# The order tables of the loop body and of the last body replaced by others, in a 17-body transformer kernel

## Chip, cores and metric

The kernel runs on one core of a Trainium2 chip. The metric is the device time of one execution in microseconds (us). The engines are TensorE (PE; its weight loads are shown apart, as PEld), VectorE (DVE), ScalarE (ACT), GpSimd (POOL) and SyncE (SP); each works through its own queue in order, and they meet only at semaphores.

## What is computed

Sixteen batches of 512 tokens with 128 features go through four residual layers, all in float32 at the interface:

```python
x = L0_attn_a_X                                  # (16, 512, 128)
x = x + _L0_attn_a_ref(_layernorm(x), ...)       # 16 heads of 64, window of 128, relative bias
x = x + _L0_ffn_ref(_layernorm(x), ...)          # 16 experts: gated q, k, v, causal attention, gated output
x = x + _L0_attn_b_ref(_layernorm(x), ...)       # per token: attention over its 16 heads of 8, rope
x = x + _L0_ffn_ref(_layernorm(x), ...)          # the same experts again
```

`_L0_attn_a_ref` adds to the logits a bias that depends on the distance of key and query and on the token. `_L0_ffn_ref` computes for each token a softmax over its gated experts (at least two of 16), projects with every expert's weights, weighs the sum, runs causal attention and projects back expert by expert. `_L0_attn_b_ref` compares the 16 heads of one token with each other.

## The kernel before

The work is cut into stages, and a stage into steps. `Q` and `A` are the first layer (layer norm, projections, logits, output); `R` is the routing of the first expert layer and `F1` its core; `B` is the third layer; `F2` is the second expert layer with its own routing. A body of the program runs one piece of each stage, for different batches (`LAG`, line 607): body `i` has `Q` and `A` of batch `i`, `R` of `i-1`, `F1` of `i-2`, `B` of `i-3` and `F2` of `i-4`. Bodies 0 to 3 are written out since some stages are missing there, bodies 4 to 15 are one hardware loop (`Fori`), and body 16, the tail, does the rest of the last batches in stages named `E1` to `E3` and `G1` to `G3` (expert layers), `R2` and `B1` to `B3`.

A step has parts, each on one engine. Those that the text needs, with the line that issues them:

- `F1.bc.e` and its kin `F2.bc.e`, `R.bc.e`, `G2.bc.e` and so on, one for each expert `e`: PE broadcasts the expert's token weights into bank X3 (L1868), DVE multiplies them with the tokens (L1630), ACT makes the high half in f16 (L1205, out FPT or, for G, QT), POOL the low half (L1145).
- `F1.mm.e`, in three parts of three matmuls each (L1743, out bank_X): the projections q, k and v of expert `e`; the first part waits for POOL's low half of `e`.
- `F2.ob`: the output projection (L1743), a weighing product (DVE L1641, or ACT in the tail), additions on POOL (L1160, L1170, L1176); behind the last of them ACT issues the DMA of `res_z` to the output (L1348).
- `A.ss`, `A.s`, `A.t`, `A.o`: logits (PE L1811), their bias and exponential (DVE L1587, ACT L1296), transposes (PE L1821), values (PE L1832). `A.g` is the bias matmul (PE L1788), which writes one of the banks that `A.ss` uses. `A.pp` is the last projection (PE L1849, DVE L1603).
- `B.ln`: statistics of a layer norm on DVE (L1443, L1447), then POOL (L1105, L1106), then DVE again (L1461). `B.bp`: rotation on POOL (L1121 to L1125). `B.bv`: the values of the third layer times its weights, on POOL, and in the tail for one half on DVE (both L1021).

At the end of each body DVE copies the residuals on (`hand_on`, L1523 to L1539): `res_z<-res_y`, `res_y<-res_x`, `res_x<-res_r`, `res_r<-res_a`. The first copy waits until the output DMA of `res_z` has landed. Only the end of the last copy lets SP load the next batch.

What stands where in each engine's queue is set by the table `ORDER`, one string for each body kind and engine. A letter is one kind of part of one stage (a lane, made by `lane`), and `in_order` takes the lane's next part at each occurrence; a digit repeats. The table thus fixes only how the lanes are interleaved: within a lane the order never changes, and so neither do the operations and their number. Waits are derived from the steps, wherever these stand.

Of the kernel before, what the change touches and what calls it, by code (L numbers as in the profile page):

```python
# [431 lines left out]
def lane(s, n):  # L432
# [98 lines left out]
    "tail": {
        "pe": (
            "a3b2cdbcadcbmancdobdcdabcadpabcdabacbadbcdcbcadbdca2bdbcabc2abcqnf2rfrfrsgegrtug2sturhs2titirisiurns"
            "jursturtkuitsiriutriuirsi2stusit2rurli3stiu2stnusdrtrdudstudabcabcstuadabybdycycavbdwdyacbdxacdbcmda"
            "nabczdabazcbdczbzdAcadaB2bBcBdnabcbaobapc2bcB3fBf2B2nfBeB2gqB2gBnrgr2gsrhst2suriutsrtuirivurswtsutru"
            "sisrt2munjrksiutiri2sisi2utisnutrliuirirtiuds2tuad2btcudanbdrscdabtcustduabcdabacdbycabaydybcncda2dx"
            "bcbdyzcadab2zc2dabzcabcdazbcAvabwcB2fB2feof2pB3g2B2g2B3hBqB2i2Briri3ristrustrsutrsustrtursutrsutrust"
            "srtusrtursurtus2rturtuststustu2iy2xy2z2iz2iAiB5iBiB3iB5iBiB"
        ),
        "dve": (  # L540
            "zpaqaABa3rarsCaDsEaFtaGauavwxaxHIyb2JcbcJbrcJscrsJtuvwJdexJxyJfgh2JrJijrkJlJshJmsnthuoJvwhxJhxyh2J2a"
            "2rasrsatuvwaLx2yaL2aMaKpaqMa2LM2ar2s2atuavwNazx2yaABrOsrOsCtDuEvwb2xbcxyFGcObOcr2s2tHuIvwOxOxOyOJ2cJ"
            "r2s2JtudvwJxJxJyJKpeJqJfghJhijr2ks2tuhvwhJxlxmynoJh2r2Js2h2atuJvwaxaxya2JrsarasatuvwLxaxMyaLaLMaraML"
            "rsMasatuvwax2yNKzbAbBbcOcbCDEOc2FGO2HIdO3JOJ8hJ2hJ5L2MLhMLhM2NPOP2OhPO2PhOPOPh2PO2"
        ),
        "act": (
            "a2mnapa6qaoa2brnd2sde2sdfcesfef2sogsh2s2hnhishshsh3sjhosh2ksh2shnhsa2sa2ouawta3wxavxamanw2xy2axy2aoz"
            "aA2aAanpAboAd2AdAnAeAcqAeAfAorA4dnfesef2s2gsohshstshshsmsnih3shosh2jh2nkh3s2haoa2snsa4uaowa2nwxwa2vw"
            "xlyayax2aoy2atzbA3dpdAd2e2cA2eAf2eAqf2A3gArA4hsh2sBs4hs2hshs3hs4uhwvxw2xywx2y3hzhA3h2AhA2h2AhABl"
        ),  # L550
        "pool": (
            "jga2kha9iahl4ilbcl2hdlecelfl2ce2lfilelcehfe2fla2la2ia4ga3ha2iaja2hmkn2oimhmn2oimn2on2ohl4il3clgbldhc"
            "le2liflecehfcelefle2afialahla5ia2ha5iajmkmn2onmnon2mon2olcl9cel2elfl3emecfmn2onmneocnmneoefn2eof"
        ),
    },
}
# [1426 lines left out]
```

## Time and profile before

| | us |
|---|---|
| median of 3 runs | 3757.9 |
| lowest and highest run | 3750.99 and 3767.24 |
| the execution that was profiled | 3752.07 |
| its span, first to last instruction | 3750.3 |

The span has three stretches: bodies 0 to 3 up to 609.2 us (where DVE makes its last copy of body 3), the twelve loop bodies up to 3277.2 us, and the tail. A body in a window view is counted from one such copy to the next.

### The profile page before, as it was taken

To read this page: it belongs to the slowest core of one execution; us is meant where nothing else is said; L and a number is where in the kernel's file an instruction comes from. 1 tells how busy PE (TensorE), PEld (TensorE's weight loads), DVE (VectorE), ACT (ScalarE), POOL (GpSimd) and SP (SyncE) were. 2 spreads that over 40 slices of the span, in tenths; PEclk is the share of its full clock that TensorE was granted. 3 is DMA by queue.
4 is the path that set the end of the run, shared out by engine and by line. 5 is a ranking of instruction groups with operands and counts; after the bars stand their busy time and mean duration, and the time that the engine had idled before them with its cause. 6 is when DMAs were issued, how large, how long until landed. Compare 5 with 4: busy or idle time off the path is not lost.

```text
span 3750.3 us, 69069 instructions
## 1 busy us (share of the span) xinstructions
PE 3456.2 (92%) x19335; PEld 2014.7 (54%) x19335; DVE 2395.0 (64%) x6663; ACT 2040.5 (54%) x5273; POOL 2007.9 (54%) x1884
## 2 busy tenths in 40 slices
PE   5799999999999999999999999999999999988687
PEld 2675665565645556464555646556564555633233
DVE  2533566766747666675766757576674757688874
ACT  4576565646545465554546555454654546434445
POOL 1001454755647465565746647475564746556565
PEclk8889999999999999999999999999999999999899
DMA  5232132212112021221212112121211212100000
GB/s 166 78 128 88 60 102 65 69 41 85 52 41 85 30 87 50 70 68 41 69 41 85 52 59 84 41 69 41 85 52 44 82 31 96 38 1 1 1 4 9
DMA packets 183266, 223.90 MB, mean 60 GB/s; under 512 B 14873, under 2 KB 163738, under 8 KB 166170
## 3 DMA queue, kind: packets, MB, share of 16 engines
q1 hardware_dynamic: 166002, 214.16, 17.9%
q10 hardware_dynamic: 16808, 4.52, 0.5%
q8 instruction: 182, 2.98, 0.4%
q14 instruction: 274, 2.24, 0.2%
HBM read 145.26 MB, written 73.40 MB: 58 GB/s over the span
## 4 chain that ended last, share of the span: by engine, by line
PE 69%; DVE 13%; issue 6%; POOL 6%; ACT 2%; DMA 2%; DVEq 0%; POOLq 0%; ACTq 0%; SPq 0%
PE bank_X L1743 25%; PE bank_OV L1832 7%; PE bank_S L1743 5%; PE bank_S L1811 5%; PE bank_TP L1821 4%; PE bank_X L1868 4%; PE bank_TP L1849 4%; PE bank_TP L1743 2%; POOL xs L1160 2%; DVE gt L1453 2%; PE bank_X L1907 2%; PE bank_OV L1743 2%; PE bank_X L1893 2%; DVE L L1587 1%; PE bank_S L1788 1%
## 5 line engine op out<-in xcount | busy, mean ns | idle before, releaser
L1743 PE MATMUL bank_X<-FPT,wf 128*128 128x512 f16 x4176 | 1032.6, 387 | 25.6 <-issue 20.9
L1145 POOL TENSOR_TENSOR FPT<-xs,FPT 128x512 f16<-128x512 f32 x464 | 550.1, 1190 | 549.7 <-ACT FPT L1205 548.6
L1743 PEld LDWEIGHTS bank_X<-FPT,wf 128*128 128x128 f16 x4176 | 386.8, 100 | 499.1 <-issue 119.2
L1296 ACT ACTIVATE L<-L,nmx 128x256 f32<-128x256 f32 (+1 forms) x1024 | 479.6, 472 | 199.8 <-DVE nmx L1587 199.7
L1630 DVE TENSOR_TENSOR xs<-bank_X,f_xT 128x512 f32<-128x512 f32 x464 | 320.2, 690 | 381.5 <-PE bank_X L1868 362.5
L1160 POOL TENSOR_TENSOR xs<-xs 128x512 f32<-128x512 f32 x324 | 414.6, 1280 | 273.5 <-DVE xs L1641 247.0
L1205 ACT ACTIVATE FPT<-xs 128x512 f16<-128x512 f32 x464 | 287.6, 626 | 462.5 <-DVE xs L1630 462.4
L1832 PEld LDWEIGHTS bank_OV<-V,PT 128*128 128x128 f32 x3584 | 456.1, 193 | 76.3 <-ACT PT L1205 26.9
L1832 PE MATMUL bank_OV<-V,PT 128*128 128x64 f32 x3584 | 478.5, 275 | 17.4 <-ACT PT L1205 8.1
L1205 ACT ACTIVATE PT<-bank_TP 128x512 f32<-128x512 f32 (+1 forms) x512 | 275.4, 538 | 330.3 <-PE bank_TP L1821 328.5
L1587 DVE CUSTOM_DVE_ANT_0 L<-bank_S,E 128x256 f32<-128x256 f32 (+1 forms) x1024 | 345.8, 387 | 170.2 <-PE bank_S L1811 121.4
L1021 POOL TENSOR_TENSOR W<-att,qkvb 128x1024 f32<-128x1024 f32 x116 | 339.1, 2936 | 151.0 <-ACT att L1359 151.0
L1743 PE MATMUL bank_X<-wf,qv 128*128 128x512 f16 x1392 | 363.0, 381 | 1.5 <-DVE lg L1616 1.0
L1641 DVE TENSOR_TENSOR xs<-bank_X,rw 128x512 f32<-128x512 f32 x416 | 277.4, 684 | 72.5 <-PE bank_X L1743 52.3
L1821 PE MATMUL bank_TP<-ident,L 128*128 128x128 f32 x1792 | 291.0, 279 | 8.9 <-ACT PT L1205 3.0
L1811 PE MATMUL bank_S<-KT,QT 64*128 64x256 f32 (+1 forms) x2048 | 269.8, 380 | 12.4 <-DVE nmx L1587 6.2
L1821 PEld LDWEIGHTS bank_TP<-ident,L 128*128 128x128 f32 x1792 | 212.9, 146 | 81.7 <-issue 30.2
L1205 ACT ACTIVATE G<-bank_S 128x512 f32<-128x512 f32 x256 | 151.6, 594 | 149.6 <-PE bank_S L1788 135.2
L1868 PE MATMUL bank_X<-rwT,select 48*128 48x512 bf16 x464 | 181.3, 391 | 50.0 <-DVE xs L1630 49.6
L1811 PEld LDWEIGHTS bank_S<-KT,QT 64*128 64x128 f32 x2048 | 172.0, 190 | 82.7 <-issue 47.7
L1296 ACT ACTIVATION_READ_ACCUMULATOR L<-L,nmx 128x1 f32 x1024 | 194.3, 190 | 0.0
L1743 PEld LDWEIGHTS bank_X<-wf,qv 128*128 128x128 f16 x1392 | 133.6, 102 | 109.5 <-issue 14.3
(308 smaller groups left out, 5467.4 us busy)
## 6 DMA issues: line engine op xcount, KB each, us to landing
E<-bias_scratch SPq DMA_DIRECT2D x128, 1024.0 KB, 4.8
bias_scratch<-G SPq DMA_DIRECT2D x128, 512.0 KB, 4.5
res_a<-in_L_attn_a_X SPq DMA_DIRECT2D x16, 256.0 KB, 2.9
out<-res_z ACTq DMA_DIRECT2D x13, 256.0 KB, 2.6
bias_scratch<-E SPq DMA_DIRECT2D x2, 1024.0 KB, 6.5
V<-in_L_attn_a_Wq SPq DMA_DIRECT2D x1, 512.0 KB, 4.9
V<-in_L_attn_a_Wk SPq DMA_DIRECT2D x1, 512.0 KB, 6.2
V<-in_L_attn_a_Wv SPq DMA_DIRECT2D x1, 512.0 KB, 7.4
```

Source lines behind the costliest of these rows:

```text
L1021: return engine.tensor_tensor(out=W[:, half * 1024:half * 1024 + 1024].rearrange("p (h d g) -> p h d g", d=DB, g=HB), in0=att[:, half * 12 ...
L1145: v.tensor_tensor(out=xparts[:, e % 4, 1], in0=xs[:, e % 4], in1=xparts[:, e % 4, 0], op=ALU.subtract).then_inc(lo_pool[g].sem, 1)
L1160: v.tensor_tensor(out=to, in0=to, in1=xs[:, part_of(t, q)], op=ALU.add).then_inc(out_adds[g]["pool"].sem, 1)
L1205: return v.activation(dst, src, ACT.Copy, scale=scale)
L1296: i = v.activation(L[:, u % LOGITS, h, lo:], L[:, u % LOGITS, h, lo:], ACT.Exp, bias=nmx[:, u % LOGITS, h:h + 1], scale=-1.0, accum_out=su ...
L1587: i = v.tensor_tensor_reduce(out=L[:, u % LOGITS, h, lo:], in0=bank[n][:, h * 2 * P + lo:(h + 1) * 2 * P], in1=E[:, p // 4, head % 8, lo:] ...
L1630: v.tensor_tensor(out=xs[:, e % 4], in0=filled_bank(bank_of(s))[:, :], in1=f_xT[:, :], op=ALU.mult).then_inc(free[bank_of(s)].sem, 1)
L1743: last = mm(to, w(i), xv(j), start=start and n == 0, stop=stop and n == 2)
L1811: i = mm(into[:, h * 2 * P + lo:(h + 1) * 2 * P], QT[part, head // 2, cols(t)], KT[part, head // 2, max(t - 1, 0) * P:(t + 1) * P], start= ...
L1821: i = trp(to[:, cols(n)], L[:, u % LOGITS, h, cols(c)], ident[:, :])
L1832: i = mm(bank["OV"][:, head % 8 * DQ:(head % 8 + 1) * DQ], PT[:, u % 2, h * len(keys) + n, :], V[:, kt, head * DQ:(head + 1) * DQ], start= ...
L1868: mm(clear(bank_of(s))[:, :], select[:, s[3]:s[3] + 1].to_broadcast([3 * NE, P]), rwT[:, :], start=True, stop=True).then_inc(full[bank_of( ...
```

## The change

Eight strings of `ORDER` are replaced: those of PE, DVE, ACT and POOL in `"loop"` and in `"tail"`. The strings for bodies 0 to 3 are the same in both kernels, and so is all code. One string of the eight:

```diff
     "loop": {
...
         "pool": (
-            "af2ef10bcd2ghih2j2kh3j2kbh3cjhjhkhj2kf3dfdf3bf2cf2dfdf3bfcd2gh2ihj2hkh2j2hkh2j2hkh2j2kf4"
+            "f2ef3af7bcd2gih3j2h3jkjbhkh2j2hkhchj2kf4dfdf3bf2cf2df2df2bcd2ghih2j2hkh2j2h2khj2kh3j2kf4"
         ),
```

VectorE, first instructions of the loop body. L1443 and L1447 are the statistics of `B.ln`; L1630 is the product of `F1.bc.4`:

```order
+L1553 ISA
+L1630 TENSOR_TENSOR xs<-bank_X,f_xT 128x512
 L1443 BN_STATS ln_b<-res_y 128x6 x4
 L917 ISA
 L1447 BN_AGGR ln_b<-ln_b 128x2 x4
-L1627 ISA
-L1553 ISA
-L1630 TENSOR_TENSOR xs<-bank_X,f_xT 128x512
```

The product of expert 4 stands ahead of the statistics of `B.ln`; the one of expert 5 still stands behind them.

ScalarE, last instructions of the loop body, before. The three rows with L1205 are the high halves of `R.bc.1` to `R.bc.3`, L1348 is the output DMA and its wait:

```order
L1205 ACTIVATE FPT<-xs 128x512
L1313 REGISTER_ALU
L1205 ACTIVATE FPT<-xs 128x512
L1313 REGISTER_ALU
L1205 ACTIVATE FPT<-xs 128x512
L1348 ISA
L1348 DMA out<-res_z 128x4x128
```

And after:

```order
L1205 ACTIVATE FPT<-xs 128x512
L1313 REGISTER_ALU
L1205 ACTIVATE FPT<-xs 128x512
L1348 ISA
L1348 DMA out<-res_z 128x4x128
L1313 REGISTER_ALU
L1205 ACTIVATE FPT<-xs 128x512
```

The output DMA stands ahead of the copy of `R.bc.3`, no longer behind it.

VectorE in the tail, before, around the product of `G2.bc.11` (the row with L1630; the one with L1021 is the value product of `B3.bv`):

```order
L1453 TENSOR_TENSOR att<-att,bm 128x256
L1453 TENSOR_TENSOR xs<-xs 128x512
L1454 TENSOR_REDUCE bm<-att 128x16
L1695 RECIPROCAL bm<-bm 128x16
L1021 TENSOR_TENSOR W<-att,qkvb 128x1024
L1453 TENSOR_TENSOR xs<-xs 128x512
L1630 TENSOR_TENSOR QT<-bank_OV,KT 128x512
```

And after:

```order
L1454 TENSOR_REDUCE bm<-att 128x16
L1630 TENSOR_TENSOR QT<-bank_OV,KT 128x512
L1453 TENSOR_TENSOR att<-att,bm 128x256
L1453 TENSOR_TENSOR gt<-gt,rank 128x64
L1454 TENSOR_REDUCE g<-gt 128x4
L1453 TENSOR_TENSOR gt<-gt,g 128x64
L1453 TENSOR_TENSOR gt<-gt 128x64
L1454 TENSOR_REDUCE g<-gt 128x4
L1454 TENSOR_REDUCE bm<-att 128x16
L1695 RECIPROCAL bm<-bm 128x16
L1021 TENSOR_TENSOR W<-att,qkvb 128x1024
```

The expert product stands ahead of the value product instead of behind it.

In words, three places more that the prediction speaks of. At the loop body's start PE before does five parts of `F1.mm`, `F1.bc.4`, two parts, `F1.bc.5`, four parts, `F1.bc.6`, and then the first part of `F1.mm.4`; after, it does four parts, `F1.bc.4`, three parts, `F1.bc.5`, two parts, then the first part of `F1.mm.4`, one part more and `F1.bc.6`. Behind `A.ss.1`, PE before has `A.t.0`, `F1.ob.1.1`, `A.t.1`, `A.g.1.1`, and after `A.t.0`, `F1.ob.1.1`, `A.g.1.1`, `A.o.0`, `A.t.1`. POOL's low half of `F2.bc.15` stood behind the rotation of `B.bp.3` and now stands ahead of it.

## Rows read from the trace of the kernel before

**Rows 1.** First part of the page: busy us, share of span, instructions.

```profile
PE 3456.2 (92%) x19335; PEld 2014.7 (54%) x19335; DVE 2395.0 (64%) x6663; ACT 2040.5 (54%) x5273; POOL 2007.9 (54%) x1884
```

**Rows 2.** Windows: length; PE, PEld, DVE, ACT, POOL busy; PE clock; DMA share, GB/s.

```profile
609.20:3277.20 2668.00, 2552.15 (x14504) 1496.82 (x14503) 1759.38 (x4993) 1452.90 (x3684) 1569.31 (x1440) 0.99 0.19 61
3277.20:3750.30 473.10, 382.85 (x1578) 164.72 (x1576) 343.14 (x670) 219.90 (x615) 288.48 (x274) 0.91 0.01 3
```

**Rows 3.** Waits of PE in the loop: who, for whom, us total, times, longest.

```profile
PE bank_X L1868 <- DVE xs L1630: 36.0, 24, 5.3
PE bank_X L1743 <- issue: 20.9, 11, 2.6
PE bank_S L1788 <- DVE nmx L1587: 14.7, 12, 1.2
...
PE bank_X L1743 <- POOL FPT L1145: 3.2, 12, 0.3
```

**Rows 4.** Waits of DVE in the loop.

```profile
DVE res_z L1523 <- DMA out<-res_z: 33.6, 12, 3.7
...
DVE ln_b L1443 <- issue: 29.0, 11, 2.8
```

**Rows 5.** Timeline over a body boundary: start, us, engine, line, what [idle before].

```profile
1937.11 0.28 DVE L1603 TENSOR_TENSOR res_a<-bank_TP,res_a 128x128 f32<-128x128 f32 x1
1937.23 0.63 ACT L1205 ACTIVATE FPT<-xs 128x512 f16<-128x512 f32 x1 [1.87 <-DVE xs L1630]
1937.38 0.38 ACTq L1348 DMA_DIRECT2D out<-res_z  x1
...
1938.97 3.41 PE L1743 MATMUL bank_X<-FPT,wf 128*128 128x512 f16 x15 [2.50 <-issue]
1939.87 0.43 DVE L1523 COPY res_z<-res_y 128x512 f32<-128x512 f32 x1 [2.48 <-DMA out<-res_z]
...
1941.42 0.43 DVE L1539 COPY res_r<-res_a 128x512 f32<-128x512 f32 x1
...
1942.31 0.39 PE L1868 MATMUL bank_X<-rwT,select 48*128 48x512 bf16 x1
...
1944.47 0.87 DVE L1443 BATCH_NORM_STATS2 ln_b<-res_y 128x6 f32<-128x128 f32 x4 [2.61 <-issue]
...
1945.79 0.69 DVE L1630 TENSOR_TENSOR xs<-bank_X,f_xT 128x512 f32<-128x512 f32 x1
...
1946.54 0.39 PE L1868 MATMUL bank_X<-rwT,select 48*128 48x512 bf16 x1 [2.44 <-DVE xs L1630]
```

**Rows 6.** Timelines of ACT, POOL and PE, each alone, just ahead of that boundary.

```profile
1934.72 0.63 ACT L1205 ACTIVATE FPT<-xs 128x512 f16<-128x512 f32 x1 [0.32 <-DVE xs L1630]
...
1932.15 0.45 POOL L1176 TENSOR_TENSOR res_z<-xs,res_z 128x128 f32<-128x128 f32 x1 [0.18 <-POOL xs L1170]
...
1933.57 0.39 PE L1868 MATMUL bank_X<-rwT,select 48*128 48x512 bf16 x1 [0.32 <-DVE xs L1630]
```

**Rows 7.** Windows at body starts, columns as in rows 2.

```profile
1947.20:1950.60 3.40, 3.40 (x10) 1.22 (x8) 1.61 (x9) 0.63 (x1) 3.22 (x5) 0.50 0.00 0
...
1053.00:1059.60 6.60, 5.66 (x13) 1.75 (x13) 2.74 (x14) 1.26 (x2) 4.76 (x6) 0.50 0.00 0
...
2162.30:2165.60 3.30, 3.30 (x9) 1.12 (x8) 1.28 (x3) 0.00 (x0) 0.00 (x0) 0.50 0.08 25
```

**Rows 8.** Waits of PE in the tail.

```profile
PE bank_S L1743 <- POOL QT L1145: 11.6, 5, 6.5
...
PE bank_X L1868 <- DVE xs L1630: 9.0, 7, 2.2
```

**Rows 9.** Timeline of DVE in the tail; then line 1021 over the span (min/median/max ns).

```profile
3551.29 4.14 DVE L1021 TENSOR_TENSOR W<-att,qkvb 128x1024 f32<-128x1024 f32 x1
...
3556.22 0.69 DVE L1630 TENSOR_TENSOR QT<-bank_OV,KT 128x512 f32<-128x512 f32 x1
...
L1021 DVE TENSOR_TENSOR W<-att,qkvb x12: 1908/2076/4137, 3311.6 to 3627.8; 128x1024 f32<-128x1024 f32 x12
```

More of the change, by code:

```diff
@@ L532 @@
         "pe": (
[L533 to L537, printed above, removed]
@@ L538 @@
-            "srtusrtursurtus2rturtuststustu2iy2xy2z2iz2iAiB5iBiB3iB5iBiB"
+            "abcabacdbdamcdnbabcdcadboacdpbacdbacdbacadbcdbcababadbcdc2abcabcnqf2rferfrsrtgug2sturgsrthsutsritsin"
+            "uirurjkistiti2sururi2si2tstu2tisrultrisri2tinusdutrsdurdtudabcdstsutuabcabcaybycdyavbdwcdaybxadcmbdn"
+            "acbdcdabczazbzdzacdAabcBbBdBacnaodBbacpb2BcaBbc2fB4nf2efB3qB3gnr3g2rghs2tutsrutirusrituvrswitusrturi"
+            "smnjtkisi2uri2tsurtsusiti2utnirlsri3dturstduaustdbudcansbdarctbcudstdaubcdaba2ycdy2bcbdczanbdyacbxda"
@@ L539 @@
+            "cdbacdabzcdzabcdbcazabAbcvBawbc2B2fBof3pBgBegB2gB2gBhB2qiB2i2Briri2risrtusrturstsutrus2rt2ursutrsurt"
+            "usrts2urturstusrtutusrtustustuiyxy3z2i2zizAB7iBiB2i2B4iB2"
         ),
         "dve": (
-            "zpaqaABa3rarsCaDsEaFtaGauavwxaxHIyb2JcbcJbrcJscrsJtuvwJdexJxyJfgh2JrJijrkJlJshJmsnthuoJvwhxJhxyh2J2a"
-            "2rasrsatuvwaLx2yaL2aMaKpaqMa2LM2ar2s2atuavwNazx2yaABrOsrOsCtDuEvwb2xbcxyFGcObOcr2s2tHuIvwOxOxOyOJ2cJ"
-            "r2s2JtudvwJxJxJyJKpeJqJfghJhijr2ks2tuhvwhJxlxmynoJh2r2Js2h2atuJvwaxaxya2JrsarasatuvwLxaxMyaLaLMaraML"
@@ L544 @@
-            "rsMasatuvwax2yNKzbAbBbcOcbCDEOc2FGO2HIdO3JOJ8hJ2hJ5L2MLhMLhM2NPOP2OhPO2PhOPOPh2PO2"
+            "zpaqaABa2rasarCsaDtaEauaFvwa2x2yGHIb2JcbcJbcJrcsrJsJtuJvwxdeJxyfgJ2rishjhkJlmJhrhstunJovwJhJhx2yh2aJ"
+            "a2JrasrstuvwaLx2yaMLaKpaLqaM2LMa3r2s2atuavwNxzxayAaBrsrCstDuEvwO2bx2yFGb2ObcrcOrs2tHuIvwO2x2yOcOJ2cJ"
+            "r2s2JtudvwJxJxJyJKpeJ2qfgh2ijr2Js2ktJulvwxh2mxynohJhJr2s2h2tauJvwaxaxya2JrsarastuavwLaxMLxMyaLMaLraM"
+            "sarasatuvwxaxyNKzAbBcb2ObOCc3DEFGO2HIdO4J7h2J9L2M2L2M2hNhPOPOPh2PO2P2OPhOhPO2"
@@ L545 @@
         ),
         "act": (
[L547 to L549 removed]
+            "amanapa7oa2qbnrd2scd2se3f2sesf2sosgshnhish2sh2sh2shjhohshkh2sh2snsasa3ouawtawawvamawnxax2yxay2ayaoaz"
+            "A3anpaA2obA3ndedeA3qcdoAdrA4nfe2f3s3gsohshts3h2smnih2s3hohjh3nhkh2shshaoa2sansa3uowawxayawnxwaxa2vxy"
@@ L550 @@
+            "a2yoyaztAbA2dpAded2e2AcfA2feAf2qA3gArA2lA2h2shs3hs8h2s2Bs2huhvw2x2yw2xyxy2h2zA2hAhAhAhAhAhAlB"
         ),
         "pool": (
-            "jga2kha9iahl4ilbcl2hdlecelfl2ce2lfilelcehfe2fla2la2ia4ga3ha2iaja2hmkn2oimhmn2oimn2on2ohl4il3clgbldhc"
-            "le2liflecehfcelefle2afialahla5ia2ha5iajmkmn2onmnon2mon2olcl9cel2elfl3emecfmn2onmneocnmneoefn2eof"
+            "jga2haka7ia2hl5ilblhdcl2celefle2clfice2lefelfhal2a3ia3ga2ha4iajahkamimhn2on2omimn2on2ohl4ilcl3gbldhc"
+            "lelelife2fche2cl2fe2faialahla4ia3ha5iajmkmn2omn2on2mon2olcl12cl2e2lfe2fmcnmnoe2nmnocfmneneon2fo"
```

16 lines of the change are left out of this document (8 added, 8 removed).

## Prediction

> **What bounds the kernel now.** I read the page's busy shares first: PE is busy 92% of the span, DVE 64%, ACT and POOL 54% [rows 1]. So PE's queue is the path, and since the change neither adds nor removes an instruction, all it can win is time in which PE stands still or runs slowly. Then I cut the span into its stretches [rows 2]: the loop's twelve bodies take 2668.0 us with PE busy for 2552.2, so PE idles 115.9 us there, 9.7 a body; the tail takes 473.1 us with PE busy for 382.9, so it idles 90.3. The reader is to see that the tail is the looser stretch by far (19% idle against 4%), but that whatever happens in the loop counts twelve times. The first 609.2 us belong to bodies 0 to 3, whose tables are not touched although the words of the change speak of them too; I leave them at zero.
>
> Next, the waits of PE in the loop by what ended them [rows 3]. The largest is a broadcast that waits for DVE's expert product: 36.0 us in 24 waits, the longest 5.3. Half of the 24 are the short one of 0.32 us ahead of `R.bc.2` [rows 6], 12 x 0.32 = 3.8 us; the other twelve, 32.2 us together, are `F1.bc.5`, the second broadcast of each body. Then come 20.9 us of "issue" in 11 waits, PE's own way round the loop's branch, and 14.7 us ahead of `A.g.1.1`.
>
> The timeline over one boundary shows why `F1.bc.5` waits [rows 5]. DVE ends its last work at 1937.39, but its first residual copy waits 2.48 us for the output DMA, which ACT issued only at 1937.38. The DMA stands behind ACT's copy of `R.bc.3`, and this waited for PE and DVE. The four copies end at 1941.85, DVE needs 2.61 us round the branch, does the statistics of `B.ln` (1944.47 to 1945.79, 1.32 us), and only then the product of `F1.bc.4`, though PE had made that bank at 1942.31 + 0.39 = 1942.7. PE stood from 1944.1 until 1946.54. So the chain of the boundary is DMA, four copies, branch, statistics, product. Over the loop the DMA costs DVE 33.6 us and the branch 29.0 [rows 4].
>
> **Part 1: the DMA ahead of `R.bc.3`.** ACT could issue it as soon as it has dispatched the copy of `R.bc.2`. At this boundary that copy starts at 1934.72 [rows 6]; the DMA followed the start of the copy ahead of it by 0.15 us [rows 5], so it would go at 1934.87. Its other condition, POOL's last addition to `res_z`, is met at 1932.15 + 0.45 = 1932.60 [rows 6]. It is 2.5 us earlier and lands, 2.5 us after its issue as now, at 1937.36, while DVE's last work ends at 1937.39. So the whole wait goes, 2.48 us here and 33.6 us over twelve boundaries on DVE, if the flight of the DMA stays as it is. What is late next on DVE is its own last work; SP's next load moves forward with the copies. Queued behind the DMA's wait on ACT is now the copy of `R.bc.3`; with the wait met 2.3 us before, it delays nobody.
>
> **Part 2: the product of `F1.bc.4` ahead of the statistics.** It saves another 1.32 us on the same chain. Together the product would start at 1945.79 - 2.48 - 1.32 = 1941.99. PE fills the bank, after four parts instead of five, at 1938.97 + 4 x 0.65 + 0.39 = 1941.96 (a part of three matmuls is 3 x 0.216 us: fifteen take 3.41 with the last one's 0.38 [rows 5]). The product is done at 1942.7. PE comes to `F1.bc.5` at 1938.97 + 7 x 0.65 + 0.32 = 1943.8, so it doesn't wait, with 1.1 us to spare. What is next: `F1.mm.4` two parts and a broadcast earlier, at 1938.97 + 9 x 0.65 + 2 x 0.32 = 1945.5; its low half needs ACT (0.63 us) and POOL (1.15 us) behind the product, 1942.7 + 1.8 = 1944.5 with some 0.3 for the semaphores, so it is in time. The statistics now lie between the products 4 and 5: product 5 would start at about 1944.2 and end at 1944.9, and `F1.bc.6` comes at 1938.97 + 11 x 0.65 + 0.64 = 1946.8. POOL's part of `B.ln` goes behind four or more low halves and is needed late.
>
> PE's wait at `F1.bc.5` is then 32.2 us less what stays where PE itself came early round the branch. In four of twelve bodies that gap of PE is below 1.1 us instead of some 2.5, and there the same sum leaves about 0.5 us each, 2 us in all. **Term 1: -30 us.**
>
> **Part 3: the clock behind the wait.** Behind the longest waits, 5.2 and 5.3 us, the granted clock is at its lower level, 0.50 (1.2 GHz), for 6.6 us, and behind the wait at 1946.54 for 3.4 us; at 2162.30, where PE had stood only the 2.5 us of its own branch, it is 0.50 too [rows 7]. At that level a matmul takes twice as long, so the loss is half of PE's busy time in the stretch: 2.8 us for the long kind, 1.7 for the short. The long kind follows `F1.bc.5` in four bodies, the short kind in three, in four others it follows the branch alone. What the wait caused should go with it: 4 x 2.8 = 11.2 us. For the three, an equal gap at the branch is left, which was followed by the lower clock in four bodies and not in these three; I take 2 of 3 x 1.7 = 5.1 us. **Term 2: -13 us**, between 0 and -16.
>
> The Trainium skill (TensorE: Matmul & The Clock Gate, Part 1, "What's actually happening" and the notes under it) says that the monitor of the clock runs free of the program, so that where a drop falls varies from run to run. By this rule the drops would not be tied to the waits that I take away; the rival on the clock, below, is that case.
>
> **Part 4: inside the loop body.** Two places are plain. `A.g.1.1` waits for a bank that DVE frees with `A.s.2` [rows 3]. DVE's order ahead of `A.s.2` is the same, and PE now has one `A.t`, two transposes of 0.11 us, less to do before it: +0.22 x 12 = +2.6 us. The wait of PE for POOL's low half, 3.2 us in 12 [rows 3], is `F2.mm.15`; the half now stands ahead of a rotation instead of behind it, so the wait goes: -3.2. For the rest of the body, nearly every step has moved a place or two. The chains are short against the distances (a product 0.7, a copy 0.6, a low half 1.2 us against several parts of 0.65), so most stay hidden. Bounds: all of PE's other idle time in the body apart from the branch, 115.9 - 32.2 - 20.9 = 62.8 us, less what is between short instructions anyhow, or as much again if new waits come. I take **term 3: -1 us**, within +/-15.
>
> **Part 5: the tail.** The largest wait is 6.5 us for POOL's low half [rows 8]. It is `G2.mm.11`, whose product stood on DVE behind the value product, which took 4.14 us [rows 9], and now stands ahead of it, while PE comes to it some 2.7 us later (three parts, a broadcast and a transpose). That wait goes, but PE only meets the next one earlier (others for products and rotations stand close behind), so I credit half, 3 us. At the tail's start the boundary is like the others: the DMA wait goes, and `E1.bc.5`, which waited 2.2 us at the longest [rows 8], comes a part earlier: 1.6 us. The other waits are drawn anew. **Term 4: -5 us**, between -20 and +15, since of 90 us idle a fifth either way is about what two or three waits like the largest make up.
>
> First what the row shows: the same DVE instruction on L1021 takes 1.91 to 4.14 us [rows 9], and the planner's list (`parts`) counts it as 1.25. The Trainium skill (GPSIMD Engine Reference, Specifications) says that POOL shares its ways into SBUF with VectorE and that the two contend when the vector instruction has two inputs there, as this one has. By that rule a table fitted with fixed durations can't know where its own products will be slow, and term 4 would be as likely above zero as below; by the row alone it would be -5.
>
> **Sum.** -30 - 13 - 1 - 5 = -49 us. Made against the profiled execution, 3752.1 us (span 3750.3 and 1.8 around it), it gives 3703. The median of the runs shown is 5.8 us above that execution, which would give 3709; I put the time between, at **3706 us**, 1.4% below the median.
>
> **Rivals.**
> - *The clock stays low.* The gap at the branch remains, and each boundary keeps one stretch at the lower level. For it: four bodies with that gap alone show it [rows 7]. Against: three with the same gap don't. Now the stretches behind a boundary cost 4 x 2.8 + 7 x 1.7 = 23.1 us, then 12 x 1.7 = 20.4, so term 2 is -3 and the sum -39: 3716 us. Chance 0.15.
> - *The wait moves on.* The statistics, now between products 4 and 5, and PE's earlier `F1.mm.4` bring the wait back a little later, or the DMA takes longer when it flies beside other work: 2 us a body returned, 24 us. Against: 1 us or more to spare at each of the three. Time 3730. Chance 0.12.
> - *More than I count.* The body's own waits for `A.g`, `A.o` and `A.ss` shrink and the tail loses two more of its large ones: another -26, 3680 us. For it: the distances in both tables are long against the chains. Chance 0.10.
> - *New waits inside the body*, the other side. The mechanism is the small banks of the first layer: `A.t`, `A.o` and `A.g` each use one bank that ACT or DVE must free, and the one at `A.g.1.1` costs 14.7 us over the loop because POOL's work slows DVE's short ones. Three such waits more give back 44 us (3750, no change), five with a tail 10 us worse give 3790, slower. It decides from 4.1 us more of waits a body on; the shift of `A.t.1` shows that the order allows for it, at 0.2 us. Chance 0.15, of which 0.05 for slower by over 0.5%.
>
> **How the numbers follow.** My forecast has 0.48, with 3690 to 3722 as its own range. The first three rivals are faster too. A measurement of this kernel tells about 0.5%, 19 us, from no change. Faster: 0.48 + 0.15 + 0.12 + 0.10 = 0.85, less 0.02 for a moved wait that returns nearly all; within 0.5%: 0.12; slower: 0.05. The range of 3670 to 3744 leaves out the far ends of the last two rivals.
>
> **What would show it.** DVE's wait for `out<-res_z` gone or below 5 us in all; PE's wait for L1630 in the loop near 6 us instead of 36.0; the loop near 2668 - 44 = 2624 us, 218.7 a body; the first 609 us equal within 1 us; fewer stretches at 0.50 behind the first broadcasts; no wait of 6 us for a low half in the tail. It is wrong if the DMA wait stays, if a new wait of over 1 us stands in every body, or if the tail is longer than 485 us.

## The result and the profile after

| | us |
|---|---|
| before, median of 4 runs (3751.0 to 3767.2) | 3755.7 |
| after, median of 4 runs (3729.7 to 3731.6) | 3730.4 |
| ratio, 95% interval | 0.9924 (0.9902 to 0.9945) |
| predicted (range) | 3706 (3670 to 3744) |
| profiled execution after, its span | 3730.3, 3728.5 |

The change makes the kernel 25 us faster, 0.8%; I had counted on 49 us. First the page's busy shares and the windows of the same three stretches (columns as in rows 1 and rows 2):

```profile
PE 3452.4 (93%) x19335; PEld 2020.3 (54%) x19335; DVE 2370.3 (64%) x6663; ACT 2051.7 (55%) x5273; POOL 1989.8 (53%) x1884
```

```profile
0.00:614.10 614.10, 522.75 (x3257) 353.29 (x3258) 292.73 (x1003) 367.74 (x974) 150.26 (x170) 0.94 0.32 99
614.10:3254.00 2639.90, 2539.44 (x14497) 1501.83 (x14496) 1734.65 (x4992) 1464.32 (x3684) 1556.51 (x1440) 0.99 0.19 61
3254.00:3728.50 474.50, 390.18 (x1584) 165.21 (x1582) 342.93 (x670) 219.59 (x615) 283.00 (x274) 0.90 0.01 3
```

Against [rows 2] the loop is 28.1 us shorter (2668.0 to 2639.9), the tail 1.4 us longer, and bodies 0 to 3, which are the same in both kernels, 4.9 us longer. In the fourteen traces of this study that unchanged stretch takes 606.7 to 618.9 us, so the 4.9 is spread between executions. In the loop PE idles 100.5 us instead of 115.9, and is busy for 12.7 us less with the same instructions.

The waits of PE in the loop, and the one of DVE for the output DMA, which answer to [rows 3, 4]:

```profile
PE bank_S L1788 <- DVE nmx L1587: 23.9, 12, 2.0
PE bank_X L1868 <- DVE xs L1630: 19.7, 26, 1.5
PE bank_S L1811 <- DVE nmx L1587: 14.7, 12, 1.2
PE bank_X L1743 <- issue: 11.2, 9, 2.5
PE bank_X L1901 <- ACT FPT L1205: 8.5, 12, 0.7
PE bank_X L1743 <- POOL FPT L1145: 7.0, 8, 2.9
```

```profile
DVE res_z L1523 <- DMA out<-res_z: 7.3, 5, 1.8
```

The DMA wait fell from 33.6 to 7.3 us, and PE's wait for the product from 36.0 to 19.7; of these, the step behind each belonging to it, `F1.bc.5` has 7.8 (0.65 a body), `R.bc.2` 7.7 and `F2.bc.2` 4.2. What the boundary gave, the body took back in part: 23.9 instead of 14.7 us at `A.g.1.1`, and 14.7 us ahead of `A.ss.14`, where there was nothing. Of the 7.0 us for a low half 5.7 are the first projection behind the branch, in two bodies, in place of the branch's own gap; `F1.mm.4` has 1.3.

The timeline over one boundary, which answers to [rows 5]:

```profile
1926.33 2.27 POOL L1145 TENSOR_TENSOR FPT<-xs,FPT 128x512 f16<-128x512 f32 x2 [1.48 <-ACT FPT L1205]
1926.72 0.38 ACTq L1348 DMA_DIRECT2D out<-res_z  x1
...
1930.25 0.28 DVE L1603 TENSOR_TENSOR res_a<-bank_TP,res_a 128x128 f32<-128x128 f32 x1
...
1930.45 0.42 DVE L1523 COPY res_z<-res_y 128x512 f32<-128x512 f32 x1
1930.97 0.43 DVE L1528 COPY res_y<-res_x 128x512 f32<-128x512 f32 x1
1931.18 1.23 POOL L1145 TENSOR_TENSOR FPT<-xs,FPT 128x512 f16<-128x512 f32 x1 [2.58 <-ACT FPT L1205]
1931.43 1.26 DVE L1532 COPY res_x<-res_r 128x512 f32<-128x512 f32 x1
1932.83 0.43 DVE L1539 COPY res_r<-res_a 128x512 f32<-128x512 f32 x1
...
1936.01 0.69 DVE L1630 TENSOR_TENSOR xs<-bank_X,f_xT 128x512 f32<-128x512 f32 x1 [2.76 <-issue]
...
1936.76 0.39 PE L1868 MATMUL bank_X<-rwT,select 48*128 48x512 bf16 x1 [1.31 <-DVE xs L1630]
...
1940.16 0.39 PE L1868 MATMUL bank_X<-rwT,select 48*128 48x512 bf16 x1
...
1940.48 2.12 PE L1743 MATMUL bank_X<-FPT,wf 128*128 128x512 f16 x9
...
1942.53 0.39 PE L1868 MATMUL bank_X<-rwT,select 48*128 48x512 bf16 x1
```

The reader is to see three things. The DMA is issued 3.5 us before DVE's last work starts and holds nobody here. The copy on L1532 takes 1.26 us instead of 0.43: it starts 0.25 us after POOL has started a low half (1931.18 + 1.23 = 1932.41) and ends at 1932.69, just behind it; before, the copies waited for the DMA and came at 0.43 us each [rows 5], when that low half was over. And `F1.bc.5` still waits 1.31 us.

The clock, in windows of the changed kernel (columns as in rows 2): in the middle of two bodies, behind a branch, and ahead of a boundary.

```profile
904.70:908.10 3.40, 3.40 (x12) 1.40 (x13) 3.01 (x11) 2.32 (x10) 1.33 (x1) 0.51 0.59 155
1785.40:1788.80 3.40, 3.40 (x13) 1.41 (x12) 3.01 (x11) 2.37 (x10) 1.33 (x1) 0.50 0.58 154
1710.30:1713.70 3.40, 3.40 (x10) 1.22 (x8) 1.11 (x3) 0.00 (x0) 0.00 (x0) 0.50 0.23 67
1921.90:1928.70 6.80, 6.65 (x25) 4.69 (x26) 1.98 (x3) 1.75 (x3) 4.86 (x6) 0.50 0.14 40
```

The 6.8 us stretches behind the first broadcasts are gone. Others have come ahead of the boundary, where the kernel before had five short ones (8.4 us lost in all, now 20); this is one of them, from its trace:

```profile
1039.20:1042.60 3.40, 3.40 (x16) 3.22 (x16) 1.29 (x2) 1.16 (x3) 2.27 (x2) 0.50 0.03 7
```

And six bodies of the changed kernel have a short one 73 to 74 us in, a place where no trace of the old tables has any. These stand behind the longest wait of the body:

```profile
1784.83 0.39 PE L1788 MATMUL bank_S<-bfun,RT 128*128 128x512 f16 x1 [2.00 <-DVE nmx L1587]
1785.06 0.73 PE L1832 MATMUL bank_OV<-V,PT 128*128 128x64 f32 x4
1785.59 0.64 PE L1821 MATMUL bank_TP<-ident,L 128*128 128x128 f32 x2
```

### The profile page after: what moved, and what is told of

The parts are those of the page before. It is cut to its first block and busy times, and to the rows that moved or that the text cites. A ratio compares the mean times of both kernels' runs of the same rounds, so it can differ in the third digit from the quotient of the medians.

```text
span 3728.5 us, 69090 instructions
## 1 busy us (share of the span) xinstructions
PE 3452.4 (93%) x19335; PEld 2020.3 (54%) x19335; DVE 2370.3 (64%) x6663; ACT 2051.7 (55%) x5273; POOL 1989.8 (53%) x1884
## 5 line engine op out<-in xcount | busy, mean ns | idle before, releaser
L1743 PE MATMUL bank_X<-FPT,wf 128*128 128x512 f16 x4176 | 1011.2, 384 | 20.2 <-issue 11.2
L1630 DVE TENSOR_TENSOR xs<-bank_X,f_xT 128x512 f32<-128x512 f32 x464 | 320.3, 690 | 438.1 <-PE bank_X L1868 372.6
L1205 ACT ACTIVATE FPT<-xs 128x512 f16<-128x512 f32 x464 | 290.0, 626 | 454.5 <-DVE xs L1630 454.1
L1832 PE MATMUL bank_OV<-V,PT 128*128 128x64 f32 x3584 | 469.1, 273 | 6.1 <-DVE AO L1597 4.5
L1205 ACT ACTIVATE PT<-bank_TP 128x512 f32<-128x512 f32 (+1 forms) x512 | 275.3, 538 | 311.5 <-PE bank_TP L1821 308.0
L1021 POOL TENSOR_TENSOR W<-att,qkvb 128x1024 f32<-128x1024 f32 x116 | 336.8, 2917 | 183.6 <-ACT att L1359 183.6
L1743 PE MATMUL bank_X<-wf,qv 128*128 128x512 f16 x1392 | 372.7, 388 | 11.2 <-ACT xs L1205 8.8
L1205 ACT ACTIVATE G<-bank_S 128x512 f32<-128x512 f32 x256 | 149.8, 592 | 175.1 <-PE bank_S L1788 164.1
```

The source lines that it names most:

```text
L1021: return engine.tensor_tensor(out=W[:, half * 1024:half * 1024 + 1024].rearrange("p (h d g) -> p h d g", d=DB, g=HB), in0=att[:, half * 12 ...
L1205: return v.activation(dst, src, ACT.Copy, scale=scale)
L1630: v.tensor_tensor(out=xs[:, e % 4], in0=filled_bank(bank_of(s))[:, :], in1=f_xT[:, :], op=ALU.mult).then_inc(free[bank_of(s)].sem, 1)
L1743: last = mm(to, w(i), xv(j), start=start and n == 0, stop=stop and n == 2)
L1832: i = mm(bank["OV"][:, head % 8 * DQ:(head % 8 + 1) * DQ], PT[:, u % 2, h * len(keys) + n, :], V[:, kt, head * DQ:(head + 1) * DQ], start= ...
```

## The experiments

In the table, "lost" is what the lower clock costs in the loop, worked out from the trace as in the prediction: half of PE's busy time in each stretch at 0.50, summed. "Rest" is the loop without it. The last three columns are from one traced execution each. Kernels with the same loop tables show how far they spread: before and tail_tables lose 31.5 and 37.6 us, with rests 0.4 us apart; after, loop_tables and change_again lose 38.4 to 44.7, with rests up to 8.5 us apart.

| kernel | median us | ratio (95%) | loop | lost | rest |
|---|---|---|---|---|---|
| before | 3755.7 | 1 | 2668.0 | 31.5 | 2636.5 |
| after | 3730.4 | 0.9924 (0.9902-0.9945) | 2639.9 | 38.4 | 2601.5 |
| loop_tables | 3723.9 | 0.9919 (0.9898-0.9939) | 2643.5 | 39.5 | 2604.0 |
| tail_tables | 3760.0 | 1.0015 (0.9998-1.0032) | 2674.5 | 37.6 | 2636.9 |
| dma_ahead | 3733.2 | 0.9939 (0.9918-0.9961) | 2649.9 | 32.0 | 2617.9 |
| dma_and_product | 3726.2 | 0.9929 (0.9905-0.9953) | 2649.4 | 30.3 | 2619.1 |
| dma_two_ahead | 3721.1 | 0.9916 (0.9890-0.9943) | 2629.7 | 11.5 | 2618.2 |
| g_later | 3716.4 | 0.9906 (0.9880-0.9931) | 2635.8 | 27.7 | 2608.1 |
| waits_and_modes | 3748.2 | 0.9982 (0.9964-1.0000) | 2660.0 | 37.7 | 2622.3 |
| inner_only | 3771.9 | 1.0022 (1.0005-1.0038) | 2689.8 | 58.7 | 2631.1 |
| g_and_s27 | 3732.9 | 0.9919 (0.9896-0.9942) | 2645.5 | 28.3 | 2617.2 |
| four_moves | 3713.7 | 0.9864 (0.9838-0.9890) | 2629.5 | 33.1 | 2596.4 |
| change_again | 3726.9 | 0.9897 (0.9869-0.9925) | 2640.2 | 44.7 | 2595.5 |
| five_moves | 3720.9 | 0.9882 (0.9855-0.9910) | 2636.6 | 30.5 | 2606.1 |

The kernel before had medians of 3755.5 (first four experiments), 3757.1 (next three), 3765.7 and 3765.8 us on the chips of the four groups, so across groups the ratio is to be compared as well. Diffs are written in steps; the letters of `ORDER` that were changed are these steps.

**The two halves of the change.** *loop_tables*: the four strings of `"loop"` alone; *tail_tables*: the four of `"tail"` alone.

> The kernel before with only the four strings of the loop body replaced; the tail keeps its old strings. Theory: the whole gain comes from the loop (2668.0 to 2639.9 us in the two traces), so this kernel is 26 us faster than the one before (23 to 29), ratio 0.993, and its time equals the changed kernel's within 5 us. Rival (the new tail gives 5 us, as I had forecast): it stays 5 us slower than the changed kernel. Rival (the two work on each other: the last loop body runs into the tail): the two halves of the change don't add up to the whole by more than 5 us.

> The kernel before with only the four strings of the tail replaced. Theory: nothing, ratio 1.000 (within 3 us), since the tail's span went from 473.1 to 474.4 us in the two traces: its wait of 6.5 us for the low half goes and others of 6.4 and 4.6 us come. Rival (my term 4): 5 us faster, ratio 0.9987, and the trace of the whole change hides it behind a lower clock in the tail (0.90 against 0.91). Rival (new waits in the tail): 3 to 8 us slower.

The gain is the loop's; loop_tables came out 30 to 32 us faster, a little above the theory's 23 to 29. The new tail gives nothing: 1.0015. Its span is 474.2 us with the old loop and 474.4 with the new; the old tail takes 473.0 in the kernel before and 467.8 to 470.8 in the nine kernels here where the DMA is early. Most of the difference is the clock: the new tail loses 31.0 to 32.3 us to the lower level in its three traces, the old one 21.0 to 28.1 in eleven; without that they take 442 to 443 and 440 to 448 us. Why the new tail meets the lower level more is open.

**The two moves at the boundary**, on the kernel before. *dma_ahead* on ACT:

```diff
 high half of R.bc.2
-high half of R.bc.3
 output DMA
+high half of R.bc.3
```

> The kernel before with one move: ACT issues the output DMA ahead of the high half of R.bc.3 in the loop, no longer behind it. Theory: DVE's wait for the DMA falls from 33.6 us to below 10, not to nought, since a DMA issued earlier flies longer (3.3 to 3.9 us instead of 2.5 to 2.9 in the trace of the changed kernel); the statistics and the product come 2 us earlier, PE's wait at F1.bc.5 falls from 2.7 us a body to about 1.0, in all 12 to 20 us faster than before, ratio 0.996. Rival (the clock decides: PE that waits less runs more at its lower level): below 8 us faster although the waits go. Rival (the wait moves to the four copies themselves): DVE's wait goes but the copies take 2.8 us instead of 2.0 in every body and the gain is below 8 us.

*dma_and_product* has on DVE besides:

```diff
-statistics of B.ln
 product of F1.bc.4
+statistics of B.ln
```

> The kernel before with the DMA move and one more: DVE does the product of F1.bc.4 ahead of the statistics of B.ln; PE's order is the old one. Theory: these two moves are all that the change does well; PE's wait at F1.bc.5 falls to below 0.7 us a body, 20 to 28 us faster than before, ratio 0.9935, as fast as the changed kernel or up to 8 us faster, since the new waits inside its body (A.g.1.1 2.0 us, A.ss.14 1.2 us, R.bc.2 0.9 us) don't come with it. Rival (the body's new order is worth something by itself): 8 us or more slower than the changed kernel. Rival (the second move is worth nothing, since PE with the old order reaches F1.bc.4 a part later): as fast as the kernel with the DMA move alone.

The DMA move alone gives 22 us of the change's 25 to 30, slightly more than its theory allowed (12 to 20); with the product it is 29 us, which the intervals don't separate. These two are nearly all of the measured gain, though not of the loop without the clock's part (2636.5, 2619.1 with both, 2595 to 2604 with the new tables). DVE's wait in the loop of dma_ahead, PE's in that of dma_ahead, then in that of dma_and_product:

```profile
DVE res_z L1523 <- DMA out<-res_z: 6.0, 4, 1.7
```

```profile
PE bank_X L1868 <- DVE xs L1630: 24.8, 21, 3.0
```

```profile
PE bank_X L1743 <- POOL FPT L1145: 14.1, 22, 3.0
PE bank_X L1868 <- DVE xs L1630: 12.7, 15, 1.9
```

`F1.bc.5` waits 1.75, then 0.82 us a body (the theories had 1.0 and below 0.7), but with the second move 0.4 us comes back at `F1.mm.4`, 0.3 at `A.g.1.1` and 0.2 in the logits 81 us into the body: the product alone moves the wait on. So in the loop without the clock's part the product gives nothing (2617.9 and 2619.1).

**The flight of the DMA.** *dma_two_ahead* is dma_and_product with the DMA ahead of the high half of `R.bc.2` too.

> The kernel with the two boundary moves, and the output DMA one high half earlier still: ahead of R.bc.2's. With the two moves alone DVE still waited for the DMA in 5 of 12 boundaries, 1.4 to 1.9 us each, about 8 us in all, because the flight is 3.4 to 3.9 us there instead of 2.5. Theory (flight, not issue, is what is left of the DMA): issued 2 us earlier it lands before DVE ends its last work in every body, the wait is 0, but in those bodies the four copies take 2.8 us instead of 2.0 and PE's own way round the branch stays, so only 2 to 5 us are won, ratio 0.9920. Rival (the DMA's flight sets PE's rhythm too): 8 us or more faster than the kernel with the two moves. Rival (issued earlier it flies as much longer, beside the transfers of that time): DVE's wait stays above 5 us.

DVE's wait is 0 in every body, and the rest of the loop is unchanged (2618.2 against 2619.1): the DMA was off the path already. The flight is 2.5 us again. The DMA views show how: the first two rows are the changed kernel from 1926 to 1931.5, in 40 slices, with the DMA issued at 1926.72, the other two this kernel from 1922.5 to 1926.5.

```profile
DMA  0000000000807789995110000000000000600020
GB/s 0 0 0 0 0 0 0 0 0 0 179 15 220 249 272 279 276 279 160 41 22 7 11 22 22 22 7 0 0 0 0 0 0 0 119 0 0 0 60 0
```

```profile
DMA  0000000000000598888889520800000000000000
GB/s 0 0 0 0 0 0 0 0 0 0 0 0 0 164 302 287 287 292 282 287 276 287 139 103 0 164 0 0 0 0 0 0 0 0 0 0 0 0 0 0
```

In the changed kernel the last packets come at 7 to 22 GB/s over some 1 us; in dma_two_ahead the rate holds to the end. The burst of 179 GB/s ahead of the changed kernel's packets, and the one of 164 behind the other's, are not the output but transfers of the kind "instruction" (1927.3 to 1927.6 of the changed kernel):

```profile
q8 instruction: 1, 0.02, 25.4%
q14 instruction: 1, 0.01, 11.9%
```

The one on q8 carries 16 KB and takes 0.9 to 1.7 us. Of the 168 boundary flights in the fourteen traces 96 take 2.9 us or more, and in every one such a transfer starts within 0.75 us of the output's first packet; of the 72 shorter flights two have one there (2.7 and 2.8 us). The output's last packet starts 0.9 to 1.3 us behind the end of that transfer, about as long as the output's packets take when nothing is beside them (1.1 us). So the flight grows by what is left of the instruction transfer; that it stands ahead of the output on one of the 16 DMA engines fits the low rate of the last packets, but the trace doesn't name the engine. An output issued one high half earlier starts ahead of it. It is the place that counts, not the lead: four of the twelve flights of the kernel before, which issues latest, take 3.0 to 3.7 us in the same way.

The median gained 5 us, within the interval; the profiled execution has only 11.5 us lost to the clock, by chance or not.

**Undoing the two moves.** *inner_only* is loop_tables without them.

> The new loop tables with the old tail and the two boundary moves undone: the output DMA behind the high half of R.bc.3 again, the statistics of B.ln ahead of the product of F1.bc.4. Theory: the two moves are the change's gain (29 us with the old tables), and the rest of the new order is worth a few us: this kernel is 3 to 12 us faster than the one before, ratio 0.998, 20 us or more slower than the new loop tables (3723.9); DVE's wait for the DMA is back above 25 us, and PE's at F1.bc.5 above 2.5 us a body. Rival (the new order is worth as much by itself, and the parts don't add): 15 us or more faster than before. Rival (the new order without the two moves is worse than the old): slower than before by 5 us or more.

By the ratio it is 8 us slower than before, the last of the cases: the new order of the loop without the two moves is a loss. The clock makes it one: without its part the loop is 5 us shorter than before (2631.1 against 2636.5). PE's waits:

```profile
PE bank_X L1868 <- DVE xs L1630: 55.0, 35, 5.2
PE bank_S L1788 <- DVE nmx L1587: 23.9, 12, 2.0
```

`F1.bc.5` waits 3.44 us a body, and 58.7 us go to the lower clock, the most of all. With the two moves this falls to 39.5; with the old tables it was 31.5, and 30.3 with the moves. So the same two moves are worth 19 us of clock in the new order and 1 in the old, in one trace each.

**The wait at A.g.1.1.** *g_later* is loop_tables with one move on PE:

```diff
 F1.ob.1.1
-A.g.1.1
 A.o.0
 A.t.1
 F1.ob.1.2
+A.g.1.1
 F1.ob.1.3
```

> The kernel with the new loop tables and the old tail, with one move on PE: A.g.1.1 behind A.o.0, A.t.1 and F1.ob.1.2 instead of ahead of them. With the new tables PE waits 2.0 us there in every body (1.2 before), and 8 of 12 bodies show a stretch at the lower clock 73 us into the body, which no kernel with the old tables shows. Theory (that wait ahead of short instructions makes the stretch): the wait falls to 0.7 us, and the mid-body stretches at 0.50 go or become at most 2; the loop is 12 to 25 us shorter than with the new tables alone (2643.5), time 3700 to 3712 us. Rival (the stretches are set by the rhythm of the bodies, not by this wait): the wait goes, the same number of low stretches stays, at this place or another; 8 to 15 us shorter. Rival (the wait only moves to the logits A.ss.2 behind it): less than 5 us shorter.

The wait falls from 2.0 to 0.3 us a body, and all eight stretches at the lower clock in the middle of the body are gone; the same place 74 us into body 9, and one behind its branch:

```profile
1777.50:1780.90 3.40, 2.97 (x24) 2.15 (x24) 3.01 (x7) 2.50 (x12) 1.33 (x1) 1.00 0.55 154
1702.40:1705.80 3.40, 3.40 (x10) 0.93 (x8) 0.96 (x3) 0.00 (x0) 0.00 (x0) 0.50 0.25 76
```

Lost to the clock: 39.5 to 27.7 us. The loop gained 7.7 us, all of it clock, since the wait itself came back as 0.6 us at `A.g.1.2`, 0.3 at `A.t.2` and 0.5 more at `A.o.4`, and 8 us more busy time. The theory held for the stretches and missed the total (12 to 25 us in the loop, 3700 to 3712), which lies just below what the rhythm rival gave. The wait alone doesn't decide it: PE waits 2.0 us at `A.g.1.1` in all twelve bodies of the changed kernel and of inner_only, and the stretch follows in six and in three.

**Nine moves at once.** *waits_and_modes* is g_later with these besides, each a swap of neighbours but for the one of `A.s.27`:

```diff
 PE: F1.bc.5 behind F1.mm.2; F1.tp.2 behind A.qk.5; F2.bc.2 behind A.t.13
 PE: B.bp.1 behind F1.ob.3.0; B.bp.2 behind F2.mm.6; R.bc.0 behind A.o.31
 DVE: R.bc.2 ahead of B.br
 DVE:
+A.s.27
 R.gl, product of F2.ob.1.1, R.gl, product of F2.ob.1.2
-A.s.27
```

> The new loop tables with the old tail and nine moves: A.g.1.1 as above; F1.bc.5, F1.tp.2 and F2.bc.2 one step later on PE; A.s.27 on DVE ahead of the products of F2.ob.1.1 and F2.ob.1.2; R.bc.2's product ahead of B.br on DVE; and three swaps on PE that put steps with part of the rows side by side (B.bp.1 next to A.ss.4, B.bp.2 next to F2.bc.8, R.bc.0 next to B.br). Theory: PE's waits at these places were 2.0, 0.65, 0.7, 0.35, 1.2 and 0.95 us a body; of these 5.8 us some 3.5 go, and each change between a matmul over all 128 partitions and one over 64 or fewer costs 0.10 us on PE (a projection matmul 216 ns ahead of another, 312 ahead of a broadcast; a broadcast 319 ahead of a projection, 7 ahead of logits), so three fewer give 0.3 us a body: the loop 2643.5 - 12 x 3.8 = 2598 us, time 3680 us (3670 to 3705). Rival (the waits move to the next steps): 10 us or less gained. Rival (the clock takes it back): PE's idle time falls by 3 us a body and stretches at the lower clock grow by more than 10 us in all.

A clear miss: 24 us slower than loop_tables. PE's largest wait is new:

```profile
PE bank_X L1862 <- DVE rwsp L1453: 23.6, 12, 2.0
```

It is `R.gt`, which waits for the routing chain on DVE (`R.gl`, `R.ge`). The swaps for the row modes brought waits of 0.6 us at `A.ss.4` and 0.3 at `F2.mm.6`, more than the 0.1 each could give. At full clock the loop is 14 us longer than g_later's (2622.3 against 2608.1), and 10 us more go to the clock.

**Which of the nine.** *g_and_s27* is g_later with the move of `A.s.27` alone.

> The kernel with A.g.1.1 later (3716.4 us), and of the other moves only one: A.s.27 on DVE ahead of the products of F2.ob.1.1 and F2.ob.1.2. The kernel with all nine moves was 32 us slower, with a new wait of 2.0 us at R.gt in every body (0.4 before). Theory (DVE has no idle time between 183 and 204 us into the body, so each piece put forward there makes the routing chain late): this move alone brings that wait back to 1.5 to 2.0 us and removes 1.2 at A.ss.14, with the lower clock behind it in nearly every body: 10 to 25 us slower than with A.g.1.1 later alone, 3726 to 3741 us. Rival (the loss came from the swaps for the row modes, whose waits at A.ss.4 and F2.mm.6 were 0.9 us together): within 6 us of 3716. Rival (it came from F1.bc.5 one step later): the same, and F1.mm.4's wait of 0.8 us is absent.

The theory held in its mechanism: `R.gt` waits 23.6 us in 12 again, and a stretch at the lower clock stands behind it in eight bodies, where g_later has none. How much it costs is less clear: 16.5 us by the medians, 5 by the ratios, 9.7 in the traced loop. The clock's total didn't grow (28.3 against 27.7 us), as the stretches are missing elsewhere. In waits_and_modes, with the same wait in every body, the stretch follows it in two. What the other moves there cost was not taken apart.

**The best version.** *four_moves* (it has five) is g_later with the swaps of `F1.tp.2`, `F2.bc.2` and `R.bc.2`, and the DMA two ahead.

> The new loop tables with the old tail, and five moves: A.g.1.1 later, F1.tp.2 and F2.bc.2 one step later on PE, R.bc.2's product ahead of B.br on DVE, and the output DMA two high halves ahead of its old place. The moves of the nine that brought new waits are left out. Theory: against A.g.1.1 later alone (loop 2635.9 us) the waits at tp.2, bc.2 and R.bc.2 give 0.3, 0.35 and 0.2 us a body, 10 us in all, and the DMA nothing at full clock; 3702 to 3712 us. Rival (the clock takes it): the stretches at 0.50 in the loop grow from 58 us by 15 or more, time 3712 to 3722. Rival (the DMA lands early in every body, and so the lower clock behind the boundary is rarer, as in the kernel with the DMA two ahead, 24 us at 0.50): 3690 to 3700.

It is the fastest by its median: 3713.7 us, 0.9864 of before, 13 us below the changed kernel where the latter was beside the same time of before (3726.9, change_again; the intervals of the two ratios overlap). Against g_later the loop without the clock gained 11.7 us, as expected; the clock took back 5.4, the stretches growing from 58 to 68 us. So the time lies 2 us above the theory's range, for the reason of the second case but not at its size.

*five_moves* swaps one pair more on DVE:

```diff
 last R.gl
-product of F2.ob.1.2
 A.s.27
+product of F2.ob.1.2
```

> The kernel with four moves on PE and DVE and the early DMA (3713.7 us), and one move more: A.s.27 on DVE ahead of the product of F2.ob.1.2 alone, and still behind the last piece of the routing chain R.gl. Theory (what costs is a piece put ahead of the routing chain, not the piece): PE's wait at A.ss.14 falls from 1.2 to 0.5 us a body, R.gt's stays at 0.4, nothing else grows; 5 to 9 us faster than 3713.7 at an equal clock, 3703 to 3711 us. Rival (DVE is full there, so the product of F2.ob.1.2 comes late and PE waits for its bank or R.gt grows all the same): R.gt or F2.ob waits grow by 0.5 us a body or more, no gain or slower. Rival (the clock takes it): idle time falls by 0.6 us a body and the time by less than 3 us.

The rival held (7 us slower by the medians, though the intervals overlap): `A.ss.14` waits 0.6 instead of 1.2 us, `R.gt` 1.6 instead of 0.4. The timelines of DVE and POOL in a body of four_moves and then of five_moves show why:

```profile
1899.84 1.27 POOL L1160 TENSOR_TENSOR xs<-xs 128x512 f32<-128x512 f32 x1 [0.18 <-POOL xs L1160]
...
1900.80 0.39 DVE L1453 TENSOR_TENSOR gt<-gt 128x64 f32<-128x64 f32 x1
1901.23 0.22 DVE L1454 TENSOR_REDUCE g<-gt 128x4 f32<-128x64 f32 x1
```

```profile
1904.73 1.27 POOL L1160 TENSOR_TENSOR xs<-xs 128x512 f32<-128x512 f32 x1 [0.18 <-POOL xs L1160]
...
1904.94 1.14 DVE L1453 TENSOR_TENSOR gt<-gt 128x64 f32<-128x64 f32 x1
1906.11 0.22 DVE L1454 TENSOR_REDUCE g<-gt 128x4 f32<-128x64 f32 x1
```

The chain's instruction on L1453 takes 0.39 or 1.14 us, and in both cases it ends 0.08 us behind the end of POOL's addition (1899.84 + 1.27 = 1901.11, and 1904.73 + 1.27 = 1906.00). In five_moves DVE reached it 0.3 us earlier in its body and ended it 0.4 us later, since POOL's additions hang on the product that was put back. That DVE has no idle time there, my reason in g_and_s27, is half of it: POOL is the other.

**The changed kernel again**, beside five_moves.

> The changed kernel itself, beside the next one on one chip, since the kernel before had medians from 3755.5 to 3765.7 us on the chips of the earlier runs. Theory: ratio 0.992 to 0.994 as before, time within 8 us of 3730; 4 to 10 us slower than the new loop tables with the old tail (3723.9), since its tail shows 31.5 us lost to the lower clock against 21 to 28 of six kernels with the old tail and the early DMA. Rival (the two tails are equal and that was chance): within 3 us of 3724. At full clock both say the same: its loop loses 35 to 42 us to the lower clock, with stretches at 0.50 about 73 us into most bodies.

The ratio (0.9897) lies lower than the first (0.9924) and than the theory's, and the intervals overlap; 3726.9 us, 3 us from loop_tables on another chip, decides nothing on the tail. Its tail took 474.5 us, 32.3 lost, as in the first trace; its loop lost 44.7, more than the 35 to 42 expected.

## Why the prediction was only half right

The time lies in the range and on the side I gave most; the size was off by half, and of the four terms only the first came.

**Term 1, the boundary (-30): right in its mechanism, too large by 6.** `F1.bc.5` gave 32.2 - 7.8 = 24.4 us. "So the whole wait goes, if the flight of the DMA stays as it is": it did not stay. Eleven of the twelve flights take 3.2 to 3.9 us, since the new time is that of the instruction transfers, while eight of the kernel before took 2.3 to 2.7. This left 7.3 us on DVE. What I didn't see either is the copy that waits behind POOL, 0.83 us in the seven boundaries where the DMA is in time. Had I asked what the copies meet when they come 2.5 us earlier, [rows 5] and POOL's timeline would have told: the low half of `R.bc.3` then runs. I held the Trainium skill's rule (GPSIMD Engine Reference, Specifications) against the tail alone; it says that POOL shares its ways into SBUF with VectorE, contending with instructions of two SBUF inputs or in a two-port mode. L1453, with two inputs in SBUF, fits it: 0.39 and 1.14 us, against 0.21 to 0.23 where no POOL instruction runs beside it. The copy has one input, so by that rule it would have to run in a two-port mode, which no trace here names; that it is held up beside POOL is measured (1.26 instead of 0.43 us).

**Term 2, the clock (-13): failed.** The cost rose from 31.5 to 38.4 us. "What the wait caused should go with it" is the step, and with it that nothing else was counted. The stretches behind the branch and `F1.bc.5`, 23.1 us of the 31.5, fell by 15 us, even more than I took. But the prediction left out the five stretches ahead of a boundary, 8.4 us, and this place grew to 20; and 10 us came in the middle of the body. Part of the rise is spread: the old loop tables alone give 31.5 and 37.6 us. The lower level comes elsewhere when it is gone from one place: of the five traces with the old loop tables four lose 30 to 38 us, with the long waits or without, and the fifth 11.5. New ones came behind the longer wait at `A.g.1.1`, and went with it. The rival on the clock (3716 us) has the right term, and allowed for too little. The one whose wait moves on hits the time, 3730 us, by luck: PE lost only some 7 of its 24 us by its means (the longer flight, the copy, and `F1.mm.4`), 5.8 more at `F1.bc.5` than I had left there and 1.3 at `F1.mm.4`. The one with new waits inside the body came in part: five places (`A.ss.14`, `A.g.1.1`, `F1.tp.2`, `F2.bc.2`, `R.bc.2`) cost 40 us more, and others gave most of it back.

**Term 3, inside the body (-1): the sum was not far off, its parts were.** I priced `A.g.1.1` at +0.2 us a body; it is 0.8. `A.ss.14` (+14.7 us) wasn't on my list, though the wait is plain in the order: `A.s.27` moved behind three output products on DVE. `F1.tp.2` costs 8.5. Against them stands busy time: without the clock's part PE is busy for 2518 to 2521 us in the five traces with the old loop order, and for 2501 in all four with the new one as it is (after, change_again, loop_tables, inner_only). These 19 us I had no term for, since I took busy time as fixed. A small piece shows in the starts: logits that start 0.008 us behind a broadcast instead of some 0.32 stand at two places of the new body and at one of the old, which is 12 x 0.31 = 3.7 us. The rest is open; part may be waits of under 0.17 us, which vanish in a matmul's modelled end (0.39 us, though the next can start 0.216 us after it). Changes between full and partial rows are not it: 111 a body before, 113 after.

**Term 4, the tail (-5): nothing.** The 6.5 us wait for the low half went, as said (2.9 is left), but ACT's `xs` came with 6.4 and DVE's `KT` with 4.6:

```profile
PE bank_X L1743 <- ACT xs L1205: 8.8, 3, 6.4
...
PE bank_TP L1862 <- DVE KT L1453: 5.1, 2, 4.6
...
PE bank_S L1743 <- POOL QT L1145: 2.9, 1, 2.9
```

The boundary's part seems to come with the old table (473.0 to between 467.8 and 470.8); but without the clock's part the old tail goes from 445.4 to between 440 and 447 and the new one from 443.2 to 442.9, so it isn't shown. The rule by which the term was as likely above zero as below was the better guide.

Sum of the loop: -24 at `F1.bc.5`, +7 clock, +9 other idle time, -20 busy time, in all -28.

**Signs.** Right: no large wait for a low half in the tail, the tail below 485 us, and fewer stretches at 0.50 behind the first broadcasts (none in the loop), which said nothing on the clock's total. Wrong: the DMA wait (7.3 us, not below 5), PE's wait on L1630 (19.7, not 6), the loop (220.0 us a body, not 218.7), the first stretch (4.9 us off). The case "a new wait of over 1 us in every body" also happened, at `A.ss.14`.

## What to carry to other kernels

Ask of every step that comes earlier what runs on the engine beside it at its new time; a wait that is removed was often also what kept two engines apart. Of a whole new order, find the one or two moves that count: here they gave nearly all of the measured gain, and the rest of the tables without them was a loss. Judge an order without the part that the clock takes too: there the rest of the tables is worth 15 us or more in the traced loops, and the clock took back about half of it. Then look which waits of about 2 us are followed by a stretch at the lower level, since breaking up one such wait gave 12 us of clock and nothing of idle time. Count the lower level over the whole body and not only behind the wait that you remove. And when a DMA is to be issued earlier, look at the DMA queues for what flies at its new time.
